# Attention score matmuls over 64 rows, maximum tiles of 1024 columns, two banks for the score pass

## The chip, the cores and the metric

The kernel runs on one core of a Trainium2 chip. The metric is the device time in microseconds of one execution of the whole program. The engines of a core work in parallel and meet only at semaphores: TensorE (PE, matmuls; the profile shows its weight loads as PEld), VectorE (DVE), ScalarE (ACT), GpSimd (POOL) and SyncE (SP, which issues most DMAs). Matmul results go to PSUM, eight banks of 512 float32 columns for each of 128 partitions.

## What is computed

The reference embeds 8 images of 1024 patches (29 features to 128), adds a position encoding and puts a class token in front (1025 tokens an image), and runs two attention layers (8 heads of 16 features) and a mixture of 64 experts:

```
h = tok(x) + pe;  h = concat(cls_tok, h)                     # 8 x 1025 x 128
h = h + attn1(layernorm(h))                                  # softmax(q k^T / 4) v, 8 heads
h = h + x1 + attn2(...) + moe(layernorm(...))                # attention, then top-2 of 64 experts
```

What the change touches is `softmax(q @ k.T * SCALE) @ v` of the 16 attention passes (8 images, 2 layers), 8 heads each, over 1024 x 1024 scores.

## The kernel before, in words

Every engine has its instruction stream written out by hand; semaphores join them. The attention stage is a row of 16 **slots**, one for each image and layer. A slot has 64 **steps**: 8 heads `h` times 8 tiles `c` of 128 rows. In each step PE does (`pe_slot`, L598):

- two **maximum matmuls** M0, M1 (`maxima`, L447, matmul at L454), for a head three ahead: queries of tile `c` against all 1024 keys, 512 columns a matmul. VectorE reduces each to a row maximum (`maxima`, L885, reduce at L888);
- two **score matmuls** S0, S1 (`scores`, L462, matmul at L470), for head `h`: keys of tile `c` against all 1024 queries, with the row maximum subtracted by an extra row of the contraction. ScalarE takes the exponential of each (L816);
- the **values matmuls** V of the step before (`values`, L473, matmul at L480): four tiles of 32 columns of the array, all 128 rows;
- in some steps a **turn**: small matmuls for the finish of the slot before, the preparation of the next, or the routing, which all go through one bank `psX` (L247). A table (`STEP`, L50) tells at which step each turn stands; semaphore `xfull` says that PE has filled the bank, `xfree` that ScalarE or VectorE has emptied it. The turns tm (maxima to row form, L460) and tv (values, L487) come in every head; others that the prediction names are q0, q1, k0, k1 (the projections), oc, o0, o1 (the output projection), qc, ck, cc, cq0, cq1, pt, co and cf (the class token's part).

One head's operands take 64 rows of the contraction: three blocks of 16 rows (high and low parts of q and k) and one row for the maximum. `qst` holds two heads in 128 rows, one in each half. `kst` (L186) holds each head alone, in its half, and zeros in the other half, so that a matmul over all 128 rows picks out the one head.

Six banks `ps` are shared: three rotate through the maximum matmuls (`3 + u % 3`, u counts matmuls), three through the score matmuls (`u % 3`). `bank_free` (L271) gives the count that PE waits for before it fills a bank again. On VectorE, each step's two reduces stand around the other VectorE work of that step (L1093 to L1132): the first ahead of it, the second behind it.

Before the slots, the maxima of the first three heads are made alone (L638). After the slots come the experts and the gathering of the result, which the change leaves alone.

Of the kernel before, what the change touches and what calls it, by code (L numbers as in the profile page):

```python
# [7 lines left out]
ALU = mybir.AluOpType  # L8
# [114 lines left out]
def build(nc, x, cls_tok, pe, tokW, wq1, wk1, wv1, bq1, bk1, bv1, wo1, bo1,  # L123
# [3 lines left out]
    with ctx:  # L127
# [57 lines left out]
        qst = sb("qst", [P, H // 2, S], F32R)  # L185
        kst = sb("kst", [P, H, S], F32R)  # L186
        zrow = sb("zrow", [NC, P])
# [4 lines left out]
        bdp = sb("bdp", [P, 2, 2, H], F32R)  # L192
        mxu = sb("mxu", [P, 2, H, NC, 3])
        mr = sb("mr", [P, H, NC], F32R)
# [75 lines left out]

        def bank_free(u):  # L271

            before = u - 3 if u >= 3 else max(v for v in range(UNITS) if v % 3 == u) - UNITS
            return before + 1


# [25 lines left out]
        def _(sp):  # L302
# [15 lines left out]
            for h in range(H):  # L318

                p0 = HALF * (h % 2) + GRP  # L320
                sp.dma_start(kst[p0:p0 + 1, h, :].bitcast(F32), mT[:, 0, :].bitcast(F32)).then_inc(s["minus"], 16)

# [4 lines left out]
            def stack(p, z=None):  # L327
# [5 lines left out]
                for h in (2 * p, 2 * p + 1):  # L333
                    for src, dst, parts in ((qh, qst[:, p, :], (0, 1)), (ql, qst[:, p, :], (2,)),
                                            (kh, kst[:, h, :], (0, 2)), (kl, kst[:, h, :], (1,))):
                        for r in parts:
                            p0 = HALF * (h % 2) + C * r
                            sp.dma_start(dst[p0:p0 + C, :].bitcast(F32),
                                         src[C * h:C * h + C, :].bitcast(F32)).then_inc(s["stk%d" % p], 16)
# [97 lines left out]
        def _(pe_):  # L437
# [9 lines left out]
            def maxima(n, h, c, i):  # L447

                if h % 2 == 0 and c == 0 and i == 0:
                    pe_.wait_ge(s["stk%d" % (h // 2)], STK * (n + 1))  # L450
                u = U_HEAD * h + 2 * c + i
                if u >= 3 or later(n):
                    pe_.wait_ge(s["p1u"], UNITS * n + (TAKEN_0 + bank_free(u)))
                pe_.matmul(ps[:, 3 + u % 3, :], qst[:, h // 2, c * P:(c + 1) * P], kst[:, h, 512 * i:512 * i + 512],  # L454
                           start=True, stop=True).then_inc(s["p1"], 1)

# [5 lines left out]
            def scores(n, h, c, i):  # L462

                u = U_HEAD * h + 2 * c + i
                if c == 0 and i == 0 and h % 2 == 0:
                    for r in range(2):
                        pe_.wait_ge(s["mrow%d" % r], 16 * (n * (H // 2) + h // 2 + 1))
                if u >= 3 or later(n):
                    pe_.wait_ge(s["exp"], UNITS * n + bank_free(u))
                pe_.matmul(ps[:, u % 3, :], kst[:, h, c * P:(c + 1) * P],  # L470
                           qst[:, h // 2, 512 * i:512 * i + 512], start=True, stop=True).then_inc(s["p2"], 1)

# [230 lines left out]
        def _(act):  # L703
# [102 lines left out]
            def act_slot(z):  # L806
                n = z.n
                for h in range(H):
                    for c in range(NC):
                        t = NC * h + c  # L810

                        for i in range(2):
                            act.wait_ge(s["p2"], UNITS * n + 2 * t + i + 1)
                            if i == 0 and (t >= 4 or z.prev):
                                act.wait_ge(s["av"], n * T_ATT + t - 3)
                            act.activation(pr[:, t % 4, 512 * i:512 * i + 512], ps[:, (2 * t + i) % 3, :], ACT.Exp,  # L816
                                           scale=SCALE).then_inc(s["exp"], 1)
# [47 lines left out]
        def _(dve):  # L865
# [18 lines left out]

            def maxima(n, w, h, c, i):  # L885
                u = U_HEAD * h + 2 * c + i
                dve.wait_ge(s["p1"], UNITS * n + u + 1)
                dve.tensor_reduce(mxu[:, w, h, c, i:i + 1], ps[:, 3 + u % 3, :], AX_X, ALU.max).then_inc(s["p1u"], 1)  # L888

            def row_maxima(n, w, h):  # L890
                dve.wait_ge(s["p1u"], UNITS * n + (TAKEN_0 + U_HEAD * (h + 1)))
                dve.tensor_reduce(mr[:, h, :], mxu[:, w, h, :, :], AX_X, ALU.max).then_inc(s["mr"], 1)

            def class_key(n, w, h):

                dve.wait_ge(s["mr"], n * H + h + 1)
                dve.tensor_tensor(pck[:, h, :], mxu[:, w, h, :, 2], mr[:, h, :].bitcast(F32),
                                  ALU.subtract).then_inc(s["pd"], 1)
# [30 lines left out]
            def prepare(z, name, link):  # L929
# [50 lines left out]
                elif name == "ck":  # L980
                    dve.tensor_reduce(mxu[:, w, :, :, 2], psX[:, 0:2 * NC * H].rearrange(
                        "p (c i h) -> p h c i", i=2, h=H), AX_X, ALU.add).then_inc(s["xfree"], 1)
# [102 lines left out]
            def dve_slot(z):  # L1085
# [4 lines left out]
                for h in range(H):  # L1090
                    for c in range(NC):
# [3 lines left out]
                        if h + 3 < H:  # L1095
                            maxima(n, w, h + 3, c, 0)
                        elif z.nxt:
                            maxima(z.n + 1, 1 - w, h + 3 - H, c, 0)
                        if c == 0 and h + 2 < H:
# [25 lines left out]
                        if z.prev and z.k in (3, 0):  # L1125
                            for name in DVE_ROUTE:
                                if t == STEP[name]:
                                    route(z, name, rlink)
                        if h + 3 < H:
                            maxima(n, w, h + 3, c, 1)  # L1130
                        elif z.nxt:
                            maxima(z.n + 1, 1 - w, h + 3 - H, c, 1)  # L1132

# [4 lines left out]
            for h in range(3):  # L1138
                for c in range(NC):
                    for i in range(2):  # L1140
                        maxima(0, 0, h, c, i)
                if h < 2:
                    row_maxima(0, 0, h)
                    class_key(0, 0, h)
# [315 lines left out]
```

## Time and profile before

| | before |
|---|---|
| median of 3 runs (lowest, highest) | 2952.05 us (2951.22, 2953.53) |
| the profiled execution: its own time, first to last instruction (span) | 2951.3 us |
| PE, DVE, ACT, POOL busy | 2546.8, 1908.3, 1615.6, 733.3 us |
| mean granted TensorE clock | 0.945 |

"Busy" is the time in which an engine has at least one instruction under way; matmuls overlap, and their ends are modelled. A row of the timeline gives the start in us from the span's start, the duration in us, the engine, line, operation, output<-inputs, the tile of the array (rows*columns), the shapes and the count of merged instructions; what stands in brackets is idle time of the engine before it, and what ended it. The granted clock is 1.00 at 2.4 GHz and 0.50 at 1.2 GHz.

### The profile page before, as it was taken

How to read it: one execution, taken by the hardware profiler on the slowest of the kernel's cores; microseconds unless marked ns; L12 is line 12 of the kernel's file. 1: busy time of each engine (PE TensorE's matmuls, PEld its weight loads, DVE VectorE, ACT ScalarE, POOL GpSimd, SP SyncE). 2: the span in 40 equal slices, each digit the busy share in tenths (PEclk: the TensorE clock that was granted, in tenths of full speed). 3: DMA queues.
4: the chain of work that ended last, by engine and by line, in shares of the span. 5: the costliest groups of instructions: out<-in, count | busy, mean ns of one | idle time of the engine just before them, and what ended most of it. 6: DMA issues, size and time to landing. Idle time of an engine off the chain costs nothing.

```text
span 2951.3 us, 59587 instructions
## 1 busy us (share of the span) xinstructions
PE 2546.8 (86%) x17992; PEld 1561.3 (53%) x17992; DVE 1908.3 (65%) x4529; ACT 1615.6 (55%) x3289; POOL 733.3 (25%) x1090
## 2 busy tenths in 40 slices
PE   3889999999999999999999999999971999999100
PEld 2445555555555555555555555555531999999100
DVE  2767777787878778777878878777832444444122
ACT  1356776666677666667776666776650444444000
POOL 2152010333401032431103143100234111111666
PEclk9999999999999999999999999999985999999555
DMA  1363102121120212111121212111001454555343
GB/s 35 64 165 80 34 13 45 23 50 31 34 34 13 36 23 50 32 34 24 24 35 22 39 33 41 24 23 34 21 6 46 145 161 151 156 154 159 93 91 72
DMA packets 142013, 173.47 MB, mean 59 GB/s; under 512 B 27831, under 2 KB 101058, under 8 KB 141744
## 3 DMA queue, kind: packets, MB, share of 16 engines
q1 hardware_dynamic: 122288, 122.76, 18.8%
q0 software_dynamic: 19456, 47.37, 5.9%
q8 instruction: 138, 2.26, 0.3%
q14 instruction: 131, 1.07, 0.1%
HBM read 71.26 MB, written 51.91 MB: 42 GB/s over the span
## 4 chain that ended last, share of the span: by engine, by line
PE 68%; issue 12%; POOL 7%; DVE 6%; ACT 5%; DMA 1%; SPq 1%; DVEq 0%; ACTq 0%; POOLq 0%
PE ps L454 15%; PE psV L480 14%; PE ps L470 12%; PE ps L682 8%; PE ps L672 3%; PE psX L514 2%; PE ps L673 2%; PE ps L674 2%; ACT pr L816 2%; POOL slots_in L1328 2%; DVE mxu L888 2%; ACT N L713 1%; POOL G L1395 1%; PE psX L528 1%; POOL N L1395 1%
## 5 line engine op out<-in xcount | busy, mean ns | idle before, releaser
L888 DVE TENSOR_REDUCE mxu<-ps 128x1 f32<-128x512 f32 x2048 | 1350.2, 683 | 437.5 <-PE ps L454 430.2
L816 ACT ACTIVATE pr<-ps 128x512 f32<-128x512 f32 x2048 | 1109.1, 594 | 496.1 <-PE ps L470 493.4
L454 PE MATMUL ps<-kst,qst 128*128 128x512 f32 x2048 | 931.8, 459 | 11.1 <-DMA kst<-kl 5.9
L470 PE MATMUL ps<-qst,kst 128*128 128x512 f32 x2048 | 810.9, 398 | 7.8 <-DMA qst<-mT 6.9
L480 PE MATMUL psV<-pr,vt 128*32 128x256 f32 x8192 | 656.9, 392 | 3.1 <-ACT avs L725 2.7
L454 PEld LDWEIGHTS ps<-kst,qst 128*128 128x128 f32 x2048 | 393.9, 193 | 245.8 <-DVE mxu L888 168.0
L470 PEld LDWEIGHTS ps<-qst,kst 128*128 128x128 f32 x2048 | 388.4, 191 | 76.8 <-issue 15.6
L480 PEld LDWEIGHTS psV<-pr,vt 128*32 128x32 f32 x8192 | 162.5, 108 | 377.1 <-issue 349.8
L1300 POOL TENSOR_TENSOR Ut<-vcb,pck 128x128 f32<-128x128 f32 x128 | 50.7, 405 | 930.0 <-ACT pck L709 918.1
L682 PE MATMUL ps<-ctxT,pr 128*128 128x128 f32 x2048 | 238.9, 275 | 0.0
L682 PEld LDWEIGHTS ps<-ctxT,pr 128*128 128x128 f32 x2048 | 236.1, 192 | 1.4
L1189 DVE TENSOR_TENSOR hb<-ps,x 128x512 f32<-128x512 f32 x64 | 44.2, 691 | 260.8 <-PE ps L682 260.8
L860 ACT ACT_TABLE_LOAD x32 | 41.1, 1283 | 291.1 <-PE ps L674 291.1
L860 ACT ACTIVATE pr<-ps,b1t 128x512 f32<-128x512 f32 x256 | 153.3, 697 | 0.4
L1328 POOL DMA_INDIRECT slots_in<-x,sidx x144 | 140.7, 977 | 45.9 <-issue 45.9
L1379 POOL DMA_DIRECT2D slots_out<-hb x64 | 48.2, 753 | 417.0 <-DVE hb L1189 398.3
L672 PE MATMUL ps<-kh,qh 128*128 128x512 f32 x256 | 116.1, 454 | 1.4
L673 PE MATMUL ps<-kh,ql 128*128 128x512 f32 x256 | 102.4, 400 | 0.0
L674 PE MATMUL ps<-kl,qh 128*128 128x512 f32 x256 | 102.0, 399 | 0.0
L1249 POOL TENSOR_TENSOR sm<-st 128x9 f32<-128x9 f32 x32 | 6.8, 212 | 327.4 <-DVE st L925 326.1
L672 PEld LDWEIGHTS ps<-kh,qh 128*128 128x128 f32 x256 | 79.7, 311 | 11.4 <-ACT pr L860 10.9
L673 PEld LDWEIGHTS ps<-kh,ql 128*128 128x128 f32 x256 | 81.0, 316 | 0.1
(222 smaller groups left out, 2580.9 us busy)
## 6 DMA issues: line engine op xcount, KB each, us to landing
qst<-qh SPq DMA_DIRECT2D x256, 64.0 KB
kst<-kh SPq DMA_DIRECT2D x256, 64.0 KB
slots_in<-G POOLq DMA_DIRECT2D x64, 256.0 KB, 5.0
N<-slots_in SPq DMA_DIRECT2D x64, 256.0 KB, 4.3
nT<-in_w SPq DMA_DIRECT2D x64, 256.0 KB, 4.5
ctxT<-in_w SPq DMA_DIRECT2D x64, 256.0 KB, 2.6
slots_out<-hb POOLq DMA_DIRECT2D x64, 256.0 KB, 3.9
qst<-ql SPq DMA_DIRECT2D x128, 64.0 KB
```

Of the source, the lines that this page charges most:

```text
L454: pe_.matmul(ps[:, 3 + u % 3, :], qst[:, h // 2, c * P:(c + 1) * P], kst[:, h, 512 * i:512 * i + 512], start=True, stop=True).then_inc(s[" ...
L470: pe_.matmul(ps[:, u % 3, :], kst[:, h, c * P:(c + 1) * P], qst[:, h // 2, 512 * i:512 * i + 512], start=True, stop=True).then_inc(s["p2"], 1)
L480: mm = pe_.matmul(psV[32 * j:32 * j + 32, 0:256], vt[:, w, c, h, :], pr[:, t % 4, 256 * j:256 * j + 256], start=(c == 0), stop=(c == NC - 1))
L514: mm = pe_.matmul(psX[:, :], (wq if name[0] == "q" else wk)[:, a, :], nT[:, 1 + 4 * i:5 + 4 * i, :].rearrange("p c s -> p (c s)"), start=T ...
L672: pe_.matmul(ps[:, f, :], w1h[i][:, f:F:FC], xh[i], start=True, stop=False)
L673: pe_.matmul(ps[:, f, :], w1l[i][:, f:F:FC], xh[i], start=False, stop=False)
L674: pe_.matmul(ps[:, f, :], w1h[i][:, f:F:FC], xl[i], start=False, stop=True).then_inc(s["hp"], 1)
L682: mm = pe_.matmul(ps[:, 4 + i, c * P:(c + 1) * P], hid[i][:, f, c * P:(c + 1) * P], w2t[i][:, f, :], start=(f == 0), stop=(f == FC - 1))
L816: act.activation(pr[:, t % 4, 512 * i:512 * i + 512], ps[:, (2 * t + i) % 3, :], ACT.Exp, scale=SCALE).then_inc(s["exp"], 1)
L860: act.activation(hid[i][:, f, :], ps[:, f, :], ACT.Gelu_apprx_tanh, bias=b1t[:, f, bass.ds(e, 1)]).then_inc(s["gl"], 1)
L888: dve.tensor_reduce(mxu[:, w, h, c, i:i + 1], ps[:, 3 + u % 3, :], AX_X, ALU.max).then_inc(s["p1u"], 1)
L1328: pool.indirect_dma_start(out=slots_in, out_offset=bass.IndirectOffsetOnAxis(ap=sidx[:, c, k:k + 1], axis=0), in_=x2[:, c, :], in_offset=N ...
```

## The change

Three things change together. `kst` holds two heads in 128 rows, like `qst`, and both score matmuls take the 64 rows of one head as operands, the upper or the lower half by the parity of the head. The maximum pass gets four banks, as two tiles of 1024 columns: M0 and M1 fill one tile, one VectorE instruction reduces it, and PE waits for the tile two back (at M0 only). The score pass gets two banks: S0 and S1 each wait for the exponential of the same half one step before. VectorE's one reduce stands where the first of the two stood.

```diff
@@ -183,14 +183,14 @@
...
         qst = sb("qst", [P, H // 2, S], F32R)
-        kst = sb("kst", [P, H, S], F32R)
+        kst = sb("kst", [P, H // 2, S], F32R)
         zrow = sb("zrow", [NC, P])
...
         bdp = sb("bdp", [P, 2, 2, H], F32R)
-        mxu = sb("mxu", [P, 2, H, NC, 3])
+        mxu = sb("mxu", [P, 2, H, NC, 2])
         mr = sb("mr", [P, H, NC], F32R)
@@ -268,11 +268,6 @@
...
-        def bank_free(u):
-
-            before = u - 3 if u >= 3 else max(v for v in range(UNITS) if v % 3 == u) - UNITS
-            return before + 1
-
@@ -318,7 +313,7 @@
...
                 p0 = HALF * (h % 2) + GRP
-                sp.dma_start(kst[p0:p0 + 1, h, :].bitcast(F32), mT[:, 0, :].bitcast(F32)).then_inc(s["minus"], 16)
+                sp.dma_start(kst[p0:p0 + 1, h // 2, :].bitcast(F32), mT[:, 0, :].bitcast(F32)).then_inc(s["minus"], 16)
@@ -332,7 +327,7 @@
...
                     for src, dst, parts in ((qh, qst[:, p, :], (0, 1)), (ql, qst[:, p, :], (2,)),
-                                            (kh, kst[:, h, :], (0, 2)), (kl, kst[:, h, :], (1,))):
+                                            (kh, kst[:, p, :], (0, 2)), (kl, kst[:, p, :], (1,))):
                         for r in parts:
@@ -448,11 +443,14 @@
...
                     pe_.wait_ge(s["stk%d" % (h // 2)], STK * (n + 1))
-                u = U_HEAD * h + 2 * c + i
-                if u >= 3 or later(n):
-                    pe_.wait_ge(s["p1u"], UNITS * n + (TAKEN_0 + bank_free(u)))
-                pe_.matmul(ps[:, 3 + u % 3, :], qst[:, h // 2, c * P:(c + 1) * P], kst[:, h, 512 * i:512 * i + 512],
-                           start=True, stop=True).then_inc(s["p1"], 1)
+                m = NC * h + c
+                if i == 0 and (m >= 2 or later(n)):
+                    pe_.wait_ge(s["p1u"], T_ATT * n + (TAKEN_0 + m - 1))
+                half = slice(HALF * (h % 2), HALF * (h % 2) + HALF)
+                mm = pe_.matmul(ps[:, 2 * (m % 2) + i, :], qst[half, h // 2, c * P:(c + 1) * P],
+                                kst[half, h // 2, 512 * i:512 * i + 512], start=True, stop=True)
+                if i == 1:
+                    mm.then_inc(s["p1"], 1)
@@ -465,10 +463,11 @@
...
                         pe_.wait_ge(s["mrow%d" % r], 16 * (n * (H // 2) + h // 2 + 1))
-                if u >= 3 or later(n):
-                    pe_.wait_ge(s["exp"], UNITS * n + bank_free(u))
-                pe_.matmul(ps[:, u % 3, :], kst[:, h, c * P:(c + 1) * P],
-                           qst[:, h // 2, 512 * i:512 * i + 512], start=True, stop=True).then_inc(s["p2"], 1)
+                if u >= 2 or later(n):
+                    pe_.wait_ge(s["exp"], UNITS * n + u - 1)
+                half = slice(HALF * (h % 2), HALF * (h % 2) + HALF)
+                pe_.matmul(ps[:, 4 + u % 2, :], kst[half, h // 2, c * P:(c + 1) * P],
+                           qst[half, h // 2, 512 * i:512 * i + 512], start=True, stop=True).then_inc(s["p2"], 1)
@@ -813,7 +812,7 @@
...
                                 act.wait_ge(s["av"], n * T_ATT + t - 3)
-                            act.activation(pr[:, t % 4, 512 * i:512 * i + 512], ps[:, (2 * t + i) % 3, :], ACT.Exp,
+                            act.activation(pr[:, t % 4, 512 * i:512 * i + 512], ps[:, 4 + i, :], ACT.Exp,
                                            scale=SCALE).then_inc(s["exp"], 1)
@@ -882,19 +881,20 @@
...
-            def maxima(n, w, h, c, i):
-                u = U_HEAD * h + 2 * c + i
-                dve.wait_ge(s["p1"], UNITS * n + u + 1)
-                dve.tensor_reduce(mxu[:, w, h, c, i:i + 1], ps[:, 3 + u % 3, :], AX_X, ALU.max).then_inc(s["p1u"], 1)
+            def maxima(n, w, h, c):
+                m = NC * h + c
+                dve.wait_ge(s["p1"], T_ATT * n + m + 1)
+                dve.tensor_reduce(mxu[:, w, h, c, 0:1], ps[:, 2 * (m % 2):2 * (m % 2) + 2, :].rearrange(
+                    "p b s -> p (b s)"), AX_X, ALU.max).then_inc(s["p1u"], 1)
...
             def row_maxima(n, w, h):
-                dve.wait_ge(s["p1u"], UNITS * n + (TAKEN_0 + U_HEAD * (h + 1)))
+                dve.wait_ge(s["p1u"], T_ATT * n + (TAKEN_0 + NC * (h + 1)))
                 dve.tensor_reduce(mr[:, h, :], mxu[:, w, h, :, :], AX_X, ALU.max).then_inc(s["mr"], 1)
...
                 dve.wait_ge(s["mr"], n * H + h + 1)
-                dve.tensor_tensor(pck[:, h, :], mxu[:, w, h, :, 2], mr[:, h, :].bitcast(F32),
+                dve.tensor_tensor(pck[:, h, :], mxu[:, w, h, :, 1], mr[:, h, :].bitcast(F32),
                                   ALU.subtract).then_inc(s["pd"], 1)
@@ -978,7 +978,7 @@
...
                 elif name == "ck":
-                    dve.tensor_reduce(mxu[:, w, :, :, 2], psX[:, 0:2 * NC * H].rearrange(
+                    dve.tensor_reduce(mxu[:, w, :, :, 1], psX[:, 0:2 * NC * H].rearrange(
                         "p (c i h) -> p h c i", i=2, h=H), AX_X, ALU.add).then_inc(s["xfree"], 1)
@@ -1093,9 +1093,9 @@
...
                         if h + 3 < H:
-                            maxima(n, w, h + 3, c, 0)
+                            maxima(n, w, h + 3, c)
                         elif z.nxt:
-                            maxima(z.n + 1, 1 - w, h + 3 - H, c, 0)
+                            maxima(z.n + 1, 1 - w, h + 3 - H, c)
                         if c == 0 and h + 2 < H:
@@ -1126,10 +1126,6 @@
...
                                     route(z, name, rlink)
-                        if h + 3 < H:
-                            maxima(n, w, h + 3, c, 1)
-                        elif z.nxt:
-                            maxima(z.n + 1, 1 - w, h + 3 - H, c, 1)
@@ -1137,8 +1133,7 @@
...
                 for c in range(NC):
-                    for i in range(2):
-                        maxima(0, 0, h, c, i)
+                    maxima(0, 0, h, c)
                 if h < 2:
```

On PE the order of the matmuls stays; what each waits for changes. A plain step of the first slot before (L480 are V, L454 M0 and M1, L470 S0 and S1; `s_p1u` counts VectorE's reduces, `s_exp` ScalarE's exponentials):

```order
L480 MATMUL psV<-pr,vt 32x256 [waits s_exp]
L480 MATMUL psV<-pr,vt 32x256 x3
L454 MATMUL ps<-kst,qst 128x512 [waits s_p1u]
L470 MATMUL ps<-qst,kst 128x512 [waits s_exp]
L454 MATMUL ps<-kst,qst 128x512 [waits s_p1u]
L470 MATMUL ps<-qst,kst 128x512 [waits s_exp]
```

and the same step now, with L479, L450 and L469 for the same matmuls:

```order
L479 MATMUL psV<-pr,vt 32x256 [waits s_exp]
L479 MATMUL psV<-pr,vt 32x256 x3
L450 MATMUL ps<-kst,qst 128x512 [waits s_p1u]
L469 MATMUL ps<-qst,kst 128x512 [waits s_exp]
L450 MATMUL ps<-kst,qst 128x512
L469 MATMUL ps<-qst,kst 128x512 [waits s_exp]
```

The second maximum matmul of a step has no wait of its own any more.

On VectorE, steps 28 and 29 of the first slot (turns q0 and q1, whose results the L978 instructions take from `psX`), before; where the count is x2, the second reduce of one step and the first of the next stand together:

```order
L907 TENSOR_TENSOR den<-psX,pck 128x8
L888 TENSOR_REDUCE mxu<-ps 128x1 x2
L912 RECIPROCAL den<-den 128x8
L978 SCALAR_TENSOR_TENSOR ql<-psX,bq,qh 128x512
L888 TENSOR_REDUCE mxu<-ps 128x1 x2
L917 TENSOR_TENSOR U<-U,den 128x8x16
L978 SCALAR_TENSOR_TENSOR ql<-psX,bq,qh 128x512
L888 TENSOR_REDUCE mxu<-ps 128x1 x4
```

and now:

```order
L907 TENSOR_TENSOR den<-psX,pck 128x8
L887 TENSOR_REDUCE mxu<-ps 128x1
L912 RECIPROCAL den<-den 128x8
L978 SCALAR_TENSOR_TENSOR ql<-psX,bq,qh 128x512
L887 TENSOR_REDUCE mxu<-ps 128x1
L917 TENSOR_TENSOR U<-U,den 128x8x16
L978 SCALAR_TENSOR_TENSOR ql<-psX,bq,qh 128x512
L887 TENSOR_REDUCE mxu<-ps 128x1 x2
```

One reduce of 1024 columns stands ahead of the work that takes the bank `psX`, where half of that stood ahead of it and half behind.

## Rows read from the trace of the kernel before

**Rows 1.** The profile page: span, busy time, granted clock in 40 slices (tenths).
```profile
span 2951.3 us, 59587 instructions
...
PE 2546.8 (86%) x17992; PEld 1561.3 (53%) x17992; DVE 1908.3 (65%) x4529; ACT 1615.6 (55%) x3289; POOL 733.3 (25%) x1090
...
PEclk9999999999999999999999999999985999999555
```
**Rows 2.** Windows: stretch, its length, busy us of PE, PEld, DVE, ACT, POOL, clock.
```profile
500.00:1000.00 500.00, 486.68 (x3556) 261.06 (x3554) 396.36 (x969) 336.13 (x713) 121.98 (x199) 1.00 0.17 32
```
**Rows 3.** Score matmuls, line L470: ns min/median/max, first and last start.
```profile
L470 PE MATMUL ps<-qst,kst x2048: 386/396/767, 113.4 to 2187.7; 128*128 128x512 f32 x187
```
**Rows 4.** Timeline of PE, a plain step and the turn tm behind the next V.
```profile
1168.81 0.64 PE L480 MATMUL psV<-pr,vt 128*32 128x256 f32 x8
1169.38 0.50 PE L454 MATMUL ps<-kst,qst 128*128 128x512 f32 x1
1169.72 0.40 PE L470 MATMUL ps<-qst,kst 128*128 128x512 f32 x1
1169.96 0.40 PE L454 MATMUL ps<-kst,qst 128*128 128x512 f32 x1
1170.19 0.40 PE L470 MATMUL ps<-qst,kst 128*128 128x512 f32 x1
1170.52 0.64 PE L480 MATMUL psV<-pr,vt 128*32 128x256 f32 x8
1171.09 0.27 PE L460 MATMUL psX<-ident,mr 128*8 128x128 f32 x1
1171.12 0.48 PE L454 MATMUL ps<-kst,qst 128*128 128x512 f32 x1
1171.43 0.39 PE L470 MATMUL ps<-qst,kst 128*128 128x512 f32 x1
```
**Rows 5.** Groups of instructions by line: count, then busy us, mean ns; idle before.
```profile
L888 DVE TENSOR_REDUCE mxu<-ps 128x1 f32<-128x512 f32 x2048 | 1350.2, 683 | 437.5 <-PE ps L454 430.2
...
L480 PE MATMUL psV<-pr,vt 128*32 128x256 f32 x8192 | 656.9, 392 | 3.1 <-ACT avs L725 2.7
...
L892 DVE TENSOR_REDUCE mr<-mxu 128x8 fp32r<-128x24 f32 x128 | 21.4, 168 | 0.1
```
**Rows 6.** Timeline of PE at the turn cf: 128 rows, 8 rows, 128 rows.
```profile
1166.72 0.38 PE L551 MATMUL psX<-crd,cm 128*128 128x1 f32 x2
1167.03 0.38 PE L552 MATMUL psX<-crd,cmv 8*128 8x1 f32 x2
1167.45 0.50 PE L454 MATMUL ps<-kst,qst 128*128 128x512 f32 x1
```
**Rows 7.** Timeline of PE at the turns pt and co, with idle time before them.
```profile
1160.10 0.32 PE L543 MATMUL psX<-ident,pcs 128*128 128x128 f32 x1 [0.68 <-DVE den L907]
...
1162.73 0.64 PE L547 MATMUL psX<-vt,pcT 128*32 128x128 f32 x16 [0.71 <-DVE pcT L986]
```
**Rows 8.** Timeline of ScalarE in the step of rows 4.
```profile
1170.23 1.09 ACT L816 ACTIVATE pr<-ps 128x512 f32<-128x512 f32 x2 [0.33 <-PE ps L470]
```
**Rows 9.** Timeline of PE at a low level and in the opening; the window between.
```profile
81.71 9.55 PE L454 MATMUL ps<-kst,qst 128*128 128x512 f32 x16
...
115.15 0.40 PE L470 MATMUL ps<-qst,kst 128*128 128x512 f32 x1
...
1304.18 0.79 PE L454 MATMUL ps<-kst,qst 128*128 128x512 f32 x1 [2.72 <-issue]
1304.77 0.63 PE L470 MATMUL ps<-qst,kst 128*128 128x512 f32 x1
1305.19 0.63 PE L454 MATMUL ps<-kst,qst 128*128 128x512 f32 x1
...
1307.19 0.80 PE L454 MATMUL ps<-kst,qst 128*128 128x512 f32 x1
...
1303.00:1309.70 6.70, 5.52 (x24) 2.79 (x24) 2.92 (x6) 2.57 (x5) 5.18 (x6) 0.50 0.75 132
```
**Rows 10.** Span and mean granted clock of the core.
```profile
core 0: 2951.3 us, clock 0.945
```

## The prediction

> **What bounds the kernel now.** I read the summary first [rows 1]: of 2951.3 us TensorE (PE) is busy 86%, VectorE 65%, ScalarE 55%, and the slices put nearly all of it at the upper clock level. In one stretch of the attention stage [rows 2] PE is busy 486.68 of 500 us, VectorE 396.36, ScalarE 336.13: PE bounds this stage. The stage runs from the first score matmul at 113.4 us to the last at 2187.7 us [rows 3], 2074.3 us for 16 slots (8 images, 2 layers) of 64 steps: 129.6 us a slot, 2.03 us a step. A step is one of the 64 head and row-tile pairs: maximum matmul M0, score matmul S0, M1, S1, then the values matmuls V of the step before, then at most a few "turns" (small matmuls into the shared bank psX).
>
> A plain step, from one V to the next, takes 1.71 us (1168.81 to 1170.52) [rows 4]: V to M0 0.57, M0 to S0 0.34, then 0.24, 0.23, and S1 to V 0.33. So a score matmul that follows its like costs 0.235; the 0.34 holds 0.105 of a weight load that nothing hides, and the 0.33 holds 0.095 of draining before V's narrower tiles start. 64 such steps are 109.4 us; of the other 20.2 us a slot, 3.5 are idle PE (13.3 of 500 us) and 16.7 are turns.
>
> The profiled execution's span is 2951.3 us, 0.75 us under the median of the runs, 2952.05 us; I sum against the span and carry the result over as it is.
>
> **The change part by part, per slot.**
>
> *64 rows.* A maximum matmul of head h+3 and the score matmul of head h always lie in opposite halves of the 128 rows. Before, each took all rows. If the array runs both halves at once, each pair costs one matmul. No row shows row halves side by side; the nearest are V's column tiles: eight V matmuls of 0.39 us mean [rows 5] are done in 0.64 us [rows 4], so tiles of the array do run side by side. I take the overlap: 2 x 0.235 less a step, plus 0.105 because S0's weight load is no longer hidden: 0.36 x 64 = -23.0 us. Bounds: 0, and -30.1 with every load hidden. The Trainium skill ("TensorE: Matmul & The Clock Gate", Part 3, measured speedup) reports 3.07 times from four 32-row tiles, which no run here shows; an estimate from it is that the whole second matmul of a pair disappears, the second bound.
>
> *Row changes at turns.* The turns still use all 128 rows. Before, a turn was in the same mode as the M0 behind it: with the turn tm in between, V to S0 takes 0.91 us (1170.52 to 1171.43), as without it (1168.81 to 1169.72) [rows 4]. Now M0 changes mode again. A mode change costs 0.095 + 0.105 = 0.20 from rows 4; a change of rows is seen once, at the turn cf (128, then 8, then 128 rows): one-column matmuls that lie 0.31 and 0.42 us apart [rows 6], so it isn't free. Turns stand in 39 steps of a slot, in 48 where routing and embedding run: 43.5 x 0.20 = +8.7 us. Bounds 0 and 0.28 each (0.31 less the 0.03 from tm to M0), +12.2.
>
> *One reduce of 1024.* 512 columns take 683 ns, 24 take 168 [rows 5]: 1.055 ns a column, so 1024 take 683 + 540 = 1.22 us in place of 1.37. VectorE's work per step is 396.36/500 x 2.03 = 1.61 us, 1.32 of it reduces (1350.2/1024): it becomes 1.51. ScalarE keeps 1.36. Both stay under the step that comes out below, so this saving is hidden. It counts only in the opening maxima of three heads, where VectorE is the bound: 24 x 0.15 = -3.5 us, once.
>
> But the other VectorE work of a step, which stood between two reduces of 0.68, now stands behind the whole 1.22: 0.54 later. Where VectorE takes a turn and the next step has another turn, PE waits for the bank: already 0.68 and 0.71 us at pt and co [rows 7]. There are ten such places in a slot (steps 28, 29, 32, 36, 39, 52, 60, 61, 6, 7): 10 x 0.55 = +5.5 us. Queued behind each on PE are M0, S0 and V, for which ScalarE waits. Bounds 0 (VectorE has idle time ahead of it) and 0.78 (0.54 and a matmul).
>
> *Two score banks.* S1 now waits for the exponential of the step before. From S0 to that exponential 0.51 us (1169.72 [rows 4] to 1170.23 [rows 8]), the pair of exponentials 1.09 us [rows 8], S1's load 0.105, less 0.235 that S1 comes after S0: a step can't be under 1.47. Overlapped it would be 1.35; steps with a turn are longer anyway, so 20.5 plain ones pay 0.12: +2.5 us.
>
> Maximum tiles keep two in flight (m waits for m-2); a reduce has a whole step of slack, so I cost that at 0; without it PE would wait as above. DMAs are the same in number and size: 0.
>
> Sum: 129.6 - 23.0 + 8.7 + 5.5 + 2.5 = 123.3, that is -6.3 a slot, -101 over 16, and -3.5: **2847 us if the clock stays**.
>
> **The clock.** PE was at the lower of its two levels after pauses: a pause of 2.72 us ends at 1304.18, and the stretch behind it has a granted clock of 0.50 [rows 9]. It was low also through the opening maxima, where PE did one 512-column matmul per 0.60 us (16 in 9.55 us) and never stood still for long, and it rose only when matmuls came back to back (0.40 us long at 115.15) [rows 9]. The change makes PE's stream thinner: the same results from fewer, overlapped or half-filled passes, longer waits at ten turns. I therefore expect the level to fall at the worst places of most slots, not at two slot boundaries as now, and to come back slowly. At the lower level a step takes 3.01 us (1304.18 to 1307.19) with 0.42 from S0 to M1 [rows 9]; overlapped 3.01 - 0.84 + 0.17 = 2.34. A slot there: 64 x 2.34 + 1.76 x (16.7 + 8.7) = 194.5, 71.2 over 123.3, 1139 us over 16 slots. The gain of 104 is used up at a share of 9%, 12 us of each slot. I take 18%, 23 us a slot: more than the 6.8 us of one pause now (1303 to 1309.7 us [rows 9]), less than the half slot that lies between the stalls of steps 60 to 7 and the heavy turns of steps 28 to 32. 0.18 x 1139 = +205.
>
> The Trainium skill (same page, "A second HAM failure mode: psum-queue depth-cycling") tells of a kernel whose PE paused briefly between groups of matmuls and swung between both clock rates, losing throughput. Here that mechanism is this forecast; the trace agrees so far as levels change after pauses, and shows none in plain steps.
>
> **Forecast: 3050 us**, slower (2950 to 3285 for shares of 9 to 38%).
>
> **The rivals.**
> - *The clock stays (faster).* Pairs overlap, and the level falls as rarely as now: 2847 us, 2745 (second bound of the overlap) to 2945 (turn waits of 0.78, mode changes of 0.28). For it: slices at full level although PE already waits 0.7 us at turns. It decides below a share of 9%. Chance 0.33.
> - *No overlap (slower).* The halves run in turn: no -23.0, no wait for banks: 129.6 + 8.7 + 5.5, 14.2 more, 3175 us; with free mode changes 3036. For it: no row shows row halves together; against it, V's column tiles. I would see M0 to S0 still at 0.34. Taken 3100. Chance 0.13.
> - *The clock stays low (much slower).* Once low, thin steps never fill PE as the back-to-back matmuls at 115 us did: shares of 38 to 100%, 3285 to 3985 us. For it: 31 us at the low level in the opening; against it, both falls now end by themselves. Chance 0.16.
>
> **How the numbers follow.** Forecast 0.38, rivals 0.33, 0.13, 0.16. Faster by over 0.2% (about what a measurement here can tell from no change): 0.31 of the first rival and 0.01 of the forecast, 0.32. Within 0.2%: 0.05. Slower: 0.63. The range 2770 to 3420 leaves out the low end of the first rival (0.04) and most of the last (0.13).
>
> **What would show it.** Overlap: M and S starts in pairs, and a plain step at 1.35 to 1.5 us. Mode changes: turn to M0 about 0.3 instead of 0.03. Turn waits: PE idle on VectorE at the ten steps. Reduce: one of 1.22 us. Clock: a mean granted clock visibly below the 0.945 of now [rows 10] and matmuls of 0.63 us inside the slots; if they are at 0.40 throughout, the forecast is wrong and 2847 stands.

## The result and the profile after

The changed kernel takes **3124.93 us** (median of 4 runs, 3123.32 to 3128.89) against 2952.79 (4 runs beside them): a ratio of 1.0587, 95% interval 1.0572 to 1.0602. It is **slower by 5.9%**, 75 us over the forecast and inside the range.

From the page of the kernel after: span, busy times, granted clock by slice, and the first line of the chain of work that ended last.

```profile
span 3121.7 us, 57015 instructions
...
PE 2454.4 (79%) x17992; PEld 1328.7 (43%) x17992; DVE 1840.7 (59%) x3505; ACT 1618.5 (52%) x3289; POOL 727.8 (23%) x1090
...
PEclk9979998888989988999999898999996799999655
...
PE 37%; issue 37%; POOL 14%; DVE 7%; ACT 2%; DMA 1%; SPq 1%; POOLq 0%; DVEq 0%; ACTq 0%
```

Against [rows 1], every engine is busy for a smaller share, and of the full slices some now show 8 and 7 tenths of the clock. In the chain, PE's share was 68% before and "issue", time for which the profile names no releaser, 12%; now each is 37%. The page doesn't say where that time went; the turns below do. The clock over the whole span, and three stretches of the attention stage (columns as in [rows 2]):

```profile
core 0: 3121.7 us, clock 0.884
```
```profile
500.00:1000.00 500.00, 425.98 (x3289) 189.37 (x3286) 350.50 (x671) 307.36 (x648) 113.37 (x178) 0.91 0.16 31
1000.00:1500.00 500.00, 424.76 (x3183) 184.92 (x3182) 343.93 (x659) 306.29 (x648) 119.03 (x190) 0.89 0.15 28
1500.00:2000.00 500.00, 428.66 (x3306) 189.44 (x3306) 351.32 (x666) 309.08 (x651) 111.16 (x170) 0.91 0.16 30
```

PE is idle for 73.5 of 500 us (mean of the three) where it was idle for 13.3 [rows 2]. No other engine took its place: VectorE, the next, is busy for 351 at most (396 before). The score matmuls now run from 115.5 to 2357.3 us:

```profile
L469 PE MATMUL ps<-qst,kst x2048: 383/494/793, 115.5 to 2357.3; 64*128 64x512 f32 x187
```

That is 2241.8 us or 140.1 a slot, against 2074.3 and 129.6 [rows 3]: 167.5 of the span's 170.4 us more lie in this stage.

**What the change promised came.** PE's timeline over a plain step, V to V:

```profile
1156.06 0.64 PE L479 MATMUL psV<-pr,vt 128*32 128x256 f32 x8
1156.62 0.49 PE L450 MATMUL ps<-kst,qst 64*128 64x512 f32 x1
1156.66 0.50 PE L469 MATMUL ps<-qst,kst 64*128 64x512 f32 x1
1156.96 0.39 PE L450 MATMUL ps<-kst,qst 64*128 64x512 f32 x1
1157.15 0.49 PE L469 MATMUL ps<-qst,kst 64*128 64x512 f32 x1
1157.57 0.64 PE L479 MATMUL psV<-pr,vt 128*32 128x256 f32 x8
1158.14 0.50 PE L450 MATMUL ps<-kst,qst 64*128 64x512 f32 x1
1158.14 0.50 PE L469 MATMUL ps<-qst,kst 64*128 64x512 f32 x1
```

The halves run side by side (M0 and S0 0.00 to 0.04 us apart, where they were 0.34 apart [rows 4]) and the step is 1.51 us in place of 1.71. S1 starts 0.19 behind M1: with two score banks it waits for the exponentials of the step before.

**What it lost stands at the turns.** PE, then VectorE, at the turns q0 and q1 (steps 28 and 29), brackets showing idle time and what ended it:

```profile
1171.40 0.27 PE L487 MATMUL psX<-ident,avs 128*128 128x128 f32 x1
1171.60 0.49 PE L450 MATMUL ps<-kst,qst 64*128 64x512 f32 x1
...
1173.92 1.13 PE L513 MATMUL psX<-nT,wq 128*128 128x512 f32 x2 [1.02 <-DVE den L907]
...
1175.32 0.39 PE L450 MATMUL ps<-kst,qst 64*128 64x512 f32 x1
...
1177.76 1.13 PE L513 MATMUL psX<-nT,wq 128*128 128x512 f32 x2 [1.48 <-DVE ql L978]
```
```profile
1175.75 1.23 DVE L887 TENSOR_REDUCE mxu<-ps 128x1 f32<-128x1024 f32 x1 [1.88 <-PE ps L450]
...
1177.00 0.70 DVE L978 SCALAR_TENSOR_TENSOR ql<-psX,bq,qh 128x512 fp32r<-128x512 f32 x1
```

It is a ring. VectorE stands idle for 1.88 us until M1 is done, reduces for 1.23, and only then takes q0 out of the shared bank (0.70), for which q1 waits. Behind q1 on PE stand the next M0 and M1, for which the next reduce waits. Nothing in it overlaps: q0 to q1 is 3.84 us. PE's and VectorE's rows at the same two turns before the change:

```profile
1090.60 1.13 PE L514 MATMUL psX<-nT,wq 128*128 128x512 f32 x2
...
1091.99 0.69 DVE L888 TENSOR_REDUCE mxu<-ps 128x1 f32<-128x512 f32 x1 [0.98 <-PE ps L454]
...
1093.51 1.13 PE L514 MATMUL psX<-nT,wq 128*128 128x512 f32 x2 [0.29 <-DVE ql L978]
```

There q0 to q1 was 2.91 us. The first of the two reduces began 1.39 us behind q0, when M0 was done, and took 0.69. The one reduce begins 1.83 us behind q0, when M1 is done, and takes 1.23: it is late twice over. All q turns together (count, busy us, mean ns, then idle time before):

```profile
L513 PE MATMUL psX<-nT,wq 128*128 128x512 f32 x64 | 37.9, 676 | 39.2 <-DVE ql L978 23.3 <-DVE den L907 15.2 <-ACT nT L749 0.7
```

The same group before had 5.8 us idle ahead of it:

```profile
L514 PE MATMUL psX<-nT,wq 128*128 128x512 f32 x64 | 37.9, 676 | 5.8 <-DVE ql L978 5.1 <-ACT nT L750 0.7
```

With 16 slots of two q turns, 32 turns, the wait of one rose from 0.18 to 1.22 us.

**And the clock.** Some steps behind such waits run at the lower level:

```profile
1189.47 0.27 PE L458 MATMUL psX<-ident,mr 128*8 128x128 f32 x1 [1.56 <-DVE kl L978]
...
1191.18 0.79 PE L450 MATMUL ps<-kst,qst 64*128 64x512 f32 x1
...
1197.72 0.79 PE L450 MATMUL ps<-kst,qst 64*128 64x512 f32 x1
...
1199.88 0.79 PE L450 MATMUL ps<-kst,qst 64*128 64x512 f32 x1
```

From 1191.18 the matmuls are 0.79 us long instead of 0.49. A plain step there, M0 to M0, takes 2.16 us (3.01 before, [rows 9]). The mean clock of the three stretches is 0.903; the lower level is half of the upper, so (1 - 0.903) x 2 = 0.19 of the stage lies there, 426 us. Had these run at the upper level's 1.51 a step, they would have cost 426 x 1.51/2.16 = 298: by this estimate the level costs about **128 us**, or 8.0 a slot.

### The profile page after: what moved, and what is told of

It reads as the page before. It is cut to its first block, busy times and chain, and to the rows that moved or that the text cites. A ratio compares the mean times of both kernels' runs of the same rounds, so it can differ in the third digit from the quotient of the medians.

```text
span 3121.7 us, 57015 instructions
## 1 busy us (share of the span) xinstructions
PE 2454.4 (79%) x17992; PEld 1328.7 (43%) x17992; DVE 1840.7 (59%) x3505; ACT 1618.5 (52%) x3289; POOL 727.8 (23%) x1090
## 4 chain that ended last, share of the span: by engine, by line
PE 37%; issue 37%; POOL 14%; DVE 7%; ACT 2%; DMA 1%; SPq 1%; POOLq 0%; DVEq 0%; ACTq 0%
PE ps L450 8%; PE ps L681 7%; PE psV L479 5%; POOL slots_in L1323 4%; PE ps L671 2%; DVE mxu L887 2%; PE ps L672 2%; PE ps L673 2%; POOL sm L1257 2%; PE psX L513 2%; PE ps L469 1%; POOL G L1390 1%; POOL N L1390 1%; PE psX L663 1%; POOL x L1390 1%
## 5 line engine op out<-in xcount | busy, mean ns | idle before, releaser
L887 DVE TENSOR_REDUCE mxu<-ps 128x1 f32<-128x1024 f32 x1024 | 1245.9, 1220 | 673.0 <-PE ps L450 664.1
L469 PE MATMUL ps<-qst,kst 64*128 64x512 f32 x2048 | 886.3, 500 | 47.7 <-ACT pr L815 38.5
L450 PE MATMUL ps<-kst,qst 64*128 64x512 f32 x2048 | 843.2, 493 | 20.8 <-DVE mxu L887 13.7
L479 PE MATMUL psV<-pr,vt 128*32 128x256 f32 x8192 | 716.5, 425 | 0.2 <-ACT pr L815 0.2
L450 PEld LDWEIGHTS ps<-kst,qst 64*128 64x128 f32 x2048 | 342.8, 206 | 346.8 <-issue 221.5
L469 PEld LDWEIGHTS ps<-qst,kst 64*128 64x128 f32 x2048 | 364.6, 203 | 122.2 <-ACT pr L815 105.0
L479 PEld LDWEIGHTS psV<-pr,vt 128*32 128x32 f32 x8192 | 167.4, 112 | 369.3 <-issue 361.0
L671 PE MATMUL ps<-kh,qh 128*128 128x512 f32 x256 | 116.2, 454 | 1.4
```

Of the source, the lines that this page charges most:

```text
L450: mm = pe_.matmul(ps[:, 2 * (m % 2) + i, :], qst[half, h // 2, c * P:(c + 1) * P], kst[half, h // 2, 512 * i:512 * i + 512], start=True, s ...
L469: pe_.matmul(ps[:, 4 + u % 2, :], kst[half, h // 2, c * P:(c + 1) * P], qst[half, h // 2, 512 * i:512 * i + 512], start=True, stop=True).t ...
L479: mm = pe_.matmul(psV[32 * j:32 * j + 32, 0:256], vt[:, w, c, h, :], pr[:, t % 4, 256 * j:256 * j + 256], start=(c == 0), stop=(c == NC - 1))
L671: pe_.matmul(ps[:, f, :], w1h[i][:, f:F:FC], xh[i], start=True, stop=False)
L887: dve.tensor_reduce(mxu[:, w, h, c, 0:1], ps[:, 2 * (m % 2):2 * (m % 2) + 2, :].rearrange("p b s -> p (b s)"), AX_X, ALU.max).then_inc(s[" ...
```

## The experiments

Each was timed beside the kernel before (medians near 2952 us); the ratios are to that. The question was which part loses: the row halves, the banks, the length of the reduce, or where it stands.

| run | us | ratio (95%) |
|---|---|---|
| e1_rows64 | 2860.67 | 0.9697 (0.9681 to 0.9714) |
| e2_banks | 3149.24 | 1.0667 (1.0649 to 1.0685) |
| e3_order | 2776.19 | 0.9401 (0.9386 to 0.9417) |
| e4_split | 2903.95 | 0.9838 (0.9821 to 0.9854) |
| e5_rows64_order | 2802.88 | 0.9494 (0.9478 to 0.9510) |
| e6_banks_order | 2929.83 | 0.9924 (0.9907 to 0.9940) |
| e7_fill_m | 3077.59 | 1.0422 (1.0405 to 1.0439) |
| e8_order_only | 2955.46 | 1.0013 (1.0003 to 1.0022) |
| e9_split_order | 2783.89 | 0.9428 (0.9412 to 0.9444) |
| e10_two_score | 2894.32 | 0.9809 (0.9793 to 0.9826) |

**The row halves alone** (e1): the kernel before, 64 rows, its three and three banks and two reduces around the work kept.

```diff
-        kst = sb("kst", [P, H, S], F32R)
+        kst = sb("kst", [P, H // 2, S], F32R)
...
+                half = slice(HALF * (h % 2), HALF * (h % 2) + HALF)
-                pe_.matmul(ps[:, u % 3, :], kst[:, h, c * P:(c + 1) * P],
-                           qst[:, h // 2, 512 * i:512 * i + 512], start=True, stop=True).then_inc(s["p2"], 1)
+                pe_.matmul(ps[:, u % 3, :], kst[half, h // 2, c * P:(c + 1) * P],
+                           qst[half, h // 2, 512 * i:512 * i + 512], start=True, stop=True).then_inc(s["p2"], 1)
```

> Only the 64 rows, with the three and three banks and the two reduces of before. Theory A (the overlap gains, and PE's waits at turns behind the 1.22 us reduce, the two score banks and the clock that falls in those waits take it back): 129.6 - 23.0 + 8.7 = 115.3 us a slot, and 5.7 for a low-clock share of 8%: about 2815 us (2750 to 2900), faster than before. Theory B (the 64 rows themselves are the loss, by mode changes at the turns and a thinner stream that loses the clock, whatever the banks and reduces): 3050 us or more, low-clock share 0.15 or more, as in the changed kernel.

Measured 2860.67: faster by 92 us. With the third score bank the plain step comes down to 1.23 us:

```profile
1178.65 0.64 PE L482 MATMUL psV<-pr,vt 128*32 128x256 f32 x8
1179.22 0.49 PE L455 MATMUL ps<-kst,qst 64*128 64x512 f32 x1
1179.22 0.49 PE L472 MATMUL ps<-qst,kst 64*128 64x512 f32 x1
1179.55 0.39 PE L455 MATMUL ps<-kst,qst 64*128 64x512 f32 x1
1179.56 0.39 PE L472 MATMUL ps<-qst,kst 64*128 64x512 f32 x1
1179.88 0.42 PE L482 MATMUL psV<-pr,vt 128*32 128x256 f32 x4
```

So neither the halves nor their mode changes make the change slow.

**The banks and the reduce alone** (e2): the changed kernel, with all 128 rows again (and `kst` per head).

```diff
-                half = slice(HALF * (h % 2), HALF * (h % 2) + HALF)
+                half = slice(0, P)
```

> Only the banks and the reduce of 1024, with all 128 rows as before. Theory A: no overlap and the waits of the changed kernel, some 9 us a slot: about 3090 us (3030 to 3150), with the clock near that of before, since PE's stream is as full. Theory B: within 20 us of before (2950).

Measured 3149.24, the upper edge of the first: the loss is whole without any row half, and with the clock nearly all the time up:

```profile
500.00:1000.00 500.00, 447.75 (x3241) 239.14 (x3240) 345.94 (x657) 303.96 (x638) 112.59 (x171) 0.99 0.17 31
```

PE is idle for 52 of 500 us at a clock of 0.99. The ring is the same with no half in it (PE, VectorE, PE at q0 and q1, then all q turns):

```profile
1181.11 1.13 PE L513 MATMUL psX<-nT,wq 128*128 128x512 f32 x2 [0.80 <-DVE den L907]
...
1182.98 1.22 DVE L887 TENSOR_REDUCE mxu<-ps 128x1 f32<-128x1024 f32 x1 [1.92 <-PE ps L450]
...
1184.99 1.12 PE L513 MATMUL psX<-nT,wq 128*128 128x512 f32 x2 [1.25 <-DVE ql L978]
```
```profile
L513 PE MATMUL psX<-nT,wq 128*128 128x512 f32 x64 | 37.9, 676 | 32.5 <-DVE ql L978 19.9 <-DVE den L907 11.9 <-ACT nT L749 0.7
```

q0 to q1 is 3.88 us, 0.97 more than before, and the wait of one q turn is 1.02 us (0.18 before, 1.22 in the changed kernel). So the waits come mostly from the maximum pass and need no half; the score banks' part is small (e10, below). The level falls mainly when the thinner stream is added: the trace's clock rows show 7 falls in the attention stage here and 76 in the changed kernel, where PE has 182 waits of 0.7 to 2.0 us here (187 us in all) and 213 there (277 us).

**Where the one reduce stands** (e3): the changed kernel, with the reduce behind VectorE's other work of the step instead of ahead of it; the same four lines, moved.

```diff
-                        if h + 3 < H:
-                            maxima(n, w, h + 3, c)
-                        elif z.nxt:
-                            maxima(z.n + 1, 1 - w, h + 3 - H, c)
                         if c == 0 and h + 2 < H:
...
+                        if h + 3 < H:
+                            maxima(n, w, h + 3, c)
+                        elif z.nxt:
+                            maxima(z.n + 1, 1 - w, h + 3 - H, c)
```

> The changed kernel with VectorE's other work of a step ahead of the reduce of 1024, not behind it. Theory A: the waits at the ten turns all but go (at q1 from 1.48 us to under 0.5), the low-clock share falls under 0.08: about 2850 us (2780 to 2930). Theory B: over 3050 us, share still 0.15 to 0.19, since the stream is as thin.

Measured **2776.19**: 349 us less than the changed kernel from moving four lines, 4 us better than the expected range reached, and the best version of this study. VectorE, then PE, at q0 and q1 of one slot:

```profile
529.92 0.75 DVE L978 SCALAR_TENSOR_TENSOR ql<-psX,bq,qh 128x512 fp32r<-128x512 f32 x1 [1.23 <-ACT qh L760]
530.59 1.22 DVE L887 TENSOR_REDUCE mxu<-ps 128x1 f32<-128x1024 f32 x1
```
```profile
527.82 1.12 PE L513 MATMUL psX<-nT,wq 128*128 128x512 f32 x2
...
530.72 1.13 PE L513 MATMUL psX<-nT,wq 128*128 128x512 f32 x2 [0.55 <-DVE ql L978]
```

The bank is now emptied before the reduce: q0 to q1 is 2.90 us instead of 3.84. Over all q turns 8.9 us of idle time are left of 39.2, and the reduce itself is no shorter:

```profile
L887 DVE TENSOR_REDUCE mxu<-ps 128x1 f32<-128x1024 f32 x1024 | 1240.2, 1218 | 226.4 <-PE ps L450 215.9 <-issue 0.3
...
L513 PE MATMUL psX<-nT,wq 128*128 128x512 f32 x64 | 37.9, 676 | 8.9 <-DVE ql L978 8.2 <-ACT nT L749 0.7
```

PE works 478.66 of 500 us at a clock of 0.98:

```profile
500.00:1000.00 500.00, 478.66 (x3910) 218.64 (x3907) 421.01 (x786) 369.49 (x788) 134.15 (x219) 0.98 0.19 35
```

**Two reduces of 512 in the changed kernel's banks** (e4), one ahead of the work and one behind it, as before the change.

```diff
-                dve.tensor_reduce(mxu[:, w, h, c, 0:1], ps[:, 2 * (m % 2):2 * (m % 2) + 2, :].rearrange(
-                    "p b s -> p (b s)"), AX_X, ALU.max).then_inc(s["p1u"], 1)
+                dve.tensor_reduce(mxu[:, w, h, c, i:i + 1], ps[:, 2 * (m % 2) + i, :], AX_X, ALU.max).then_inc(s["p1u"], 1)
```

> The changed kernel with two reduces of 512 in its four banks, one ahead of VectorE's other work of a step and one behind it, as before. Theory A: half of the lateness at the turns goes, the low-clock share falls to about 0.10: about 3000 us (2930 to 3060). Theory B: 3125 us, as the changed kernel.

Measured 2903.95, 26 us under the range: half the reduce ahead of the work gives back 221 of e3's 349 us. Against the same two reduces behind the work (e9, below) half a reduce ahead costs 120 us, the whole one 349: more than in proportion. That fits a ring that sets the step only once it is longer than the rest, but part of it is the clock (the mean of the whole stage is 0.94 in e4, 0.91 in the changed kernel).

**The order on top of e1** (e5): the first call of `maxima` moved behind the work too (with its `elif` branch, as in e3).

```diff
-                            maxima(n, w, h + 3, c, 0)
...
+                            maxima(n, w, h + 3, c, 0)
...
                             maxima(n, w, h + 3, c, 1)
```

> 64 rows, three and three banks and two reduces of 512 (as e1_rows64), with VectorE's other work ahead of both reduces. Theory A: e1_rows64 loses its waits at turns, and its plain step of 1.29 us (1.51 in e3_order, which has two score banks) is worth 0.22 x 20.5 x 16 = 72 us against e3_order: about 2700 us (2650 to 2760). Theory C (VectorE's two reduces of 1.37 us a step bound it by now, so that the reduce of 1024 is what e3_order lives from): 2780 us or more.

Measured 2802.88, not the 2700 that e3's gain had suggested, and 27 us behind e3 in spite of its third score bank. Two causes were left: the one long reduce is itself worth that, or the fourth maximum bank that goes with it (e9).

**The order without the halves** (e6): e2 with e3's move, that is, e3 with all 128 rows (and `kst` per head).

```diff
-                half = slice(HALF * (h % 2), HALF * (h % 2) + HALF)
+                half = slice(0, P)
```

> e3_order with all 128 rows: two score banks, reduce of 1024, VectorE's other work first, no overlap. Theory A: waits go, the overlap is missing: about 2940 us (2900 to 2970), and the difference to e3_order, some 165 us, is what the overlap is worth once waits don't eat it. Theory D (the order alone makes e3_order fast, the overlap is worth little): 2800 us or less.

Measured 2929.83. Without any half the order is worth 3149.24 - 2929.83 = 219 us, 13.7 a slot, and the clock is 0.99 and 1.00 in the two; with the halves it is worth 349. So most of what the early reduce costs has nothing to do with the overlap. The order also decides whether the overlap counts: with the reduce behind, the halves are worth 2929.83 - 2776.19 = 154 us; with it ahead, 3149.24 - 3124.93 = 24. The rest goes into longer waits and, above all, the lower level (0.99 in e2, 0.90 in the changed kernel).

**PE kept busy in the waits** (e7): two matmuls that compute nothing of use, into the next maximum bank, ahead of ten turns. The kernel still computes the whole output; this work is added.

```diff
+                if h < H or z.nxt:
+                    pe_.wait_ge(s["p1u"], T_ATT * n + (TAKEN_0 + m - 1))
+                    for _ in range(2):
+                        pe_.matmul(ps[:, 2 * (m % 2), 0:256], ident[:, :],
+                                   pe_t[:, 0:2, :].rearrange("p c d -> p (c d)"), start=True, stop=True)
```

> The changed kernel with two useless matmuls (128 rows, 256 float32 columns, 0.43 us each at the upper level by the values matmuls' two passes) on PE ahead of ten turns of a slot (o0, o1, e1, q0, q1, qc, cc, cq0, pt, co), into the bank that the next maximum matmul fills anew. Theory A with the clock: they run in the 0.7 to 1.4 us that PE waits there, so they cost little, and the level falls less often: share from 0.19 to under 0.10, time 3050 us (3020 to 3100) although PE does more. Theory E (the level falls for the thin stream of the plain steps, or its falls cost nothing): share 0.15 or more or time 3125 us or above.

Measured 3077.59: 47 us faster than the changed kernel with more to do. The clock rose:

```profile
500.00:1000.00 500.00, 454.61 (x3515) 210.75 (x3513) 361.85 (x695) 318.89 (x676) 120.86 (x197) 0.96 0.16 31
1000.00:1500.00 500.00, 457.52 (x3449) 211.54 (x3449) 353.59 (x668) 314.43 (x666) 112.81 (x172) 0.94 0.17 31
1500.00:2000.00 500.00, 457.28 (x3471) 211.96 (x3470) 356.09 (x685) 316.37 (x672) 120.79 (x197) 0.94 0.15 27
```

The share at the lower level is (1 - 0.947) x 2 = 0.11, a little over what was expected. By the price above, 0.08 less of 2242 us are worth 0.08 x 2242 x 0.30 = 54 us (0.30 is 1 - 1.51/2.16), near the 47. That waits cost this thinner stream the clock is shown by this run (full rows keep it through such waits, e2); that no wait at all would keep it up was not tried.

**The order alone** (e8): the kernel before, with the first call of `maxima` moved behind the work too.

```diff
-                            maxima(n, w, h + 3, c, 0)
...
+                            maxima(n, w, h + 3, c, 0)
...
                             maxima(n, w, h + 3, c, 1)
```

> The kernel before with VectorE's other work ahead of both reduces of a step, nothing else. Theory A: it takes off at most the 3.5 us of idle PE a slot: 2900 to 2950 us. Theory D (the order alone makes e3_order fast): 2850 us or less.

Measured 2955.46, ratio 1.0013 (1.0003 to 1.0022): no gain, though I expected one. PE bounds this kernel, so there was little for the order to free: the waits at the q turns were 5.8 us in all and are 5.0 now. And waits grow ahead of the maximum matmuls, from 11.1 us to 30.3, of which 19.3 are for VectorE's reduces, which now both come later:

```profile
L454 PE MATMUL ps<-kst,qst 128*128 128x512 f32 x2048 | 939.2, 463 | 30.3 <-DVE mxu L888 19.3 <-DMA kst<-kl 5.8 <-issue 5.0
```

**Two short reduces behind the work, in the changed kernel's banks** (e9): e4 with its first call moved likewise.

```diff
-                            maxima(n, w, h + 3, c, 0)
...
+                            maxima(n, w, h + 3, c, 0)
...
                             maxima(n, w, h + 3, c, 1)
```

> e3_order with two reduces of 512 in its four banks, both behind VectorE's other work. It asks why e5_rows64_order (2803 us) isn't the fastest. Theory C (VectorE's own time: two reduces are 0.15 us a step longer than one): about 2810 us (2795 to 2850). Theory F (the third score bank doesn't help and the three banks of the maximum pass, where M1 waits for a reduce one and a half steps back, cost e5_rows64_order its time): as e3_order, 2776 us (2765 to 2790).

Measured 2783.89, as expected if the length is worth little: one reduce of 1024 in place of two of 512 gives 2783.89 - 2776.19 = 8 us. So the length is not what e5 lacks; by elimination it is the fourth maximum bank. The waits point there: PE stands 54.1 us ahead of e5's maximum matmuls for VectorE's reduces and 18.1 in e9. No run changed the banks alone in this order.

**Two score banks on e1** (e10).

```diff
-                    pe_.wait_ge(s["exp"], UNITS * n + bank_free(u))
+                    pe_.wait_ge(s["exp"], UNITS * n + u - 1)
...
-                pe_.matmul(ps[:, u % 3, :], kst[half, h // 2, c * P:(c + 1) * P],
+                pe_.matmul(ps[:, u % 2, :], kst[half, h // 2, c * P:(c + 1) * P],
```

> e1_rows64 with two score banks in place of three, nothing else: the price of the change's second bank edit alone. Theory A: the plain step goes from 1.29 to 1.47 or 1.51 us, 0.2 x 20.5 x 16 = 66 us, some of it hidden behind late reduces: about 2915 us (2880 to 2940). Theory G (the waits on VectorE cover it): 2861 us (2850 to 2875).

Measured 2894.32, 34 us over e1: the third score bank's price, 2.1 us a slot. e4 differs from e10 only in its maximum banks, two pairs in place of three single ones, and takes 10 us more. So neither bank edit makes the loss. What makes it is the merging of the two reduces into one that stands ahead of the work: 221 us from e4 to the changed kernel.

## Why the prediction was right, and where it was not

*Overlap: right, and a little larger than said.* A step without the bank wait is 1.23 us in e1 against 1.71 [rows 4], 0.48 less, which is the second bound (30.1 a slot, about 0.47 a step) and not the -23.0 taken: every load is hidden too. The Trainium skill ("TensorE: Matmul & The Clock Gate", Part 3, measured speedup) led to the estimate that the whole second matmul of a pair disappears; here the trace agrees, with M and S 0.00 us apart in e1 and a step 0.48 us shorter.

*Mode changes: right behind narrow turns, too low behind wide ones.* From tm to M0 took 0.03 [rows 4], and as much from the last matmul of tv; that is now 0.20 (1171.40 to 1171.60), 0.17 more where the working had 0.20. Behind the 512-column matmuls of q0, q1, k0 and k1 it is 0.50 more (q0 to M0 was 0.56 us and is 1.06), over the upper bound of 0.28.

*One reduce: right in size* (1220 ns mean in the changed kernel's group, 1.22 said) *and hidden in the steps* (8 us by e9). *In the opening it was wrong in sign*: -3.5 was said, but the first score matmul starts 2.1 us later (115.5, was 113.4 [rows 3]). VectorE there before, then now:

```profile
82.55 9.66 DVE L888 TENSOR_REDUCE mxu<-ps 128x1 f32<-128x512 f32 x16 [1.91 <-PE ps L454]
```
```profile
85.31 2.36 DVE L887 TENSOR_REDUCE mxu<-ps 128x1 f32<-128x1024 f32 x2 [0.18 <-PE ps L450]
87.85 2.36 DVE L887 TENSOR_REDUCE mxu<-ps 128x1 f32<-128x1024 f32 x2 [0.17 <-PE ps L450]
```

VectorE was the bound, as the working took it. But 16 reduces in a row took 9.66 us, 0.60 each and not 0.68, so two cost 1.21 and the one of 1024 columns 1.18: it saves 0.03 and not 0.15. And VectorE now stands still for 0.17 us before every second reduce, waiting for M1.

*Two score banks: right.* 2.5 us a slot said, 34/16 = 2.1 measured in e10; the plain step is 1.51 where at least 1.47 was worked out.

*Late turns: the step that failed.* "10 x 0.55 = +5.5 us" priced only that the reduce is longer. It left out that the one reduce can't begin before M1 is done, where the first of the two began behind M0: 0.44 us later behind q0 in the changed kernel, 0.48 in e2. A q turn so waits 0.84 us more in e2, where no half saves anything, and 1.04 more in the changed kernel, both over the upper bound of 0.78. That was the larger part; by e2 and e6 the early reduce costs 13.7 us a slot with no half at all. The smaller part is the overlap. It leaves the ring as it is (q0 to q1 3.84 us in the changed kernel, 3.88 in e2), for M0 now follows q0 0.50 us later, which uses up what the pairs save before M1 is done. So at these turns what they save on PE behind M1 turns into wait (1.48 us ahead of q1, 1.25 in e2).

The size with the halves comes from e3, where only the order differs. Its attention stage ran from 115.0 to 2013.9, 1899 us, at a mean clock of 0.96; the trace's clock rows put 135 us of that at the lower level, priced as above at 41. The rest is 116.2 a slot. The changed kernel without its 8.0 is at 132.1. By this estimate the late turns cost **15.9 us a slot, not 5.5**: +166 us over 16 slots on the sum. The other terms, taken together, nearly hold: 123.3 - 5.5 = 117.8 was said for a slot without late turns.

```profile
L469 PE MATMUL ps<-qst,kst x2048: 383/492/793, 115.0 to 2013.9; 64*128 64x512 f32 x187
```

*Clock: mechanism and share right, price too high.* A thinner stream and longer waits together were named as the cause, and neither alone makes most of the falls: 7 in e2, which has most of the waits, 20 in e3, which has the thinner stream, 76 with both. 18% was said, 19% measured; +205 was said, about 128 measured. Two slips: 0.18 x 1139 charges the share of the work, while the share read from a profile is of the time (at 194.5 against 123.3 a slot, 0.19 x 2242 x (1 - 123.3/194.5) = 156); and the lower step is 2.16, not 2.34, with the upper at 1.51, since the upper one waits for exponentials and the lower one doesn't. The point of decision at 9% falls with it.

These two errors, 166 us too little and 77 too much, pull against each other, and the other terms were 26 too much: that the forecast came within 75 us is luck. The rival "the clock stays" would not have been 2847: without the level's price the changed kernel is at about 3125 - 128 = 2997, still slower than before. *No overlap* and *the clock stays low* are excluded by the pairs and by the share. Two bounds of the first rival don't come out of its own terms (7.1 us a slot more overlap gives 2733, not 2745; 5.8 more waits and mode changes give 2940, not 2945), but nothing rests on them. The level also fell four times in the attention stage before, not twice.

## What to carry to other kernels

When a long instruction off the critical path shares an engine that works in a fixed order with short work that frees a bank, put the short work first; here four lines in another place made 349 us, and turned +5.9% into -6.0%. Merging two instructions merges their waits too: price when the one can start, and not only how long it is. Before counting a saving on the bounding engine at a place where it already waits, follow the ring through the other engine: where that sets the step, the saving turns into more wait. An edit that gains nothing in one kernel (e8) can be worth 219 or 349 us in another, and decide what a third is worth (154 us against 24).

## What the runs showed of the hardware that I had not expected

- The clock's level fell again and again behind waits of 0.7 to 2.0 us once PE's stream was thinner: 76 times in the attention stage of the changed kernel, by the trace's clock rows, where it fell 4 times before (mean clock 0.884 against 0.945). With full rows it fell 7 times, though the waits were not many fewer (182 against 213, e2). Useless matmuls in the waits gave 47 us back; I had expected the falls, but not that adding work would pay.
- Two matmuls on opposite row halves, with a semaphore wait of their own each, ran as a pair: pairs come 0.33 us apart, weight loads and all (1179.22 to 1179.55 in e1), where two matmuls took 0.58 before (0.34 and 0.24 [rows 4]).
- The length of a reduce hardly counted where it stood behind the other work: one of 1024 columns in place of two of 512 was worth 8 us of 2784. Ahead of that work, when it could start counted.
